# Moving a branch check and a buffer release inside a VectorE search round of a fused graph network kernel

**Profile.** How to read it: one execution, slowest core, us unless ns; L and a number is a source line. 1 busy time by engine, 2 the same in 40 slices (tenths; PEclk the granted TensorE clock), 3 DMA queues, 4 the chain that set the end, 5 groups by cost and what they waited for, 6 DMA issues and landing times.

```text
span 1571.3 us, 13653 instructions
## 1 busy us (share of the span) xinstructions
PE 1153.6 (73%) x4532; PEld 809.1 (51%) x4532; DVE 1224.6 (78%) x1946; ACT 560.8 (36%) x1244; POOL 236.2 (15%) x149
## 2 busy tenths in 40 slices
PE   3788798499673989990889288913950459999998
PEld 2456577377552745440545154502540347888887
DVE  2689868878786089997989898978969891677774
ACT  3455344145120357940577156710010024111110
POOL 0000010110110100200011021100120350444430
PEclk9889899799796999995999689966975689999999
DMA  5023111121100010210000001000020000122221
GB/s 161 1 94 108 68 68 38 44 68 38 61 8 4 11 57 7 94 67 34 34 34 34 34 30 39 34 34 0 27 81 0 25 0 1 57 91 86 70 87 37
DMA packets 22598, 73.22 MB, mean 47 GB/s; under 512 B 2896, under 2 KB 11024, under 8 KB 16368
## 3 DMA queue, kind: packets, MB, share of 16 engines
q1 hardware_dynamic: 16192, 60.86, 11.2%
q10 hardware_dynamic: 4608, 6.29, 1.1%
q0 software_dynamic: 1712, 5.12, 1.0%
HBM read 63.87 MB, written 8.39 MB: 46 GB/s over the span
## 4 chain that ended last, share of the span: by engine, by line
DVE 57%; PE 28%; issue 9%; ACT 3%; DVEq 1%; POOL 1%; DMA 1%; ACTq 0%; POOLq 0%
PE pM L1356 24%; DVE junk L862 18%; DVE low L902 5%; DVE top L904 5%; DVE low L958 4%; DVE nmax L840 3%; PE pL L1356 2%; DVE low L942 2%; PE pM L1466 1%; DVE low L956 1%; DVE em L967 1%; DVE em L931 1%; DVE junk L960 1%; DVE stats L801 1%; DVEq L1130 1%
## 5 line engine op out<-in xcount | busy, mean ns | idle before, releaser
L1466 PE MATMUL pM<-ident,em 128*128 128x128 f32 x448 | 67.4, 300 | 290.2 <-DVE dinv L1151 289.2
L1356 PE MATMUL pM<-g,adjb 128*128 128x512 f32 x512 | 222.9, 592 | 0.5 <-ACT g L592 0.5
L560 ACT ACTIVATE emt<-pM 128x512 f32<-128x512 f32 x128 | 70.5, 596 | 427.8 <-PE pM L1466 427.8
L1466 PEld LDWEIGHTS pM<-ident,em 128*128 128x128 f32 x448 | 58.5, 155 | 306.3 <-DVE dinv L1151 297.0
L862 DVE SCALAR_TENSOR_TENSOR junk<-ew,cur 128x2048 uint8<-128x2048 f32 x88 | 204.7, 2380 | 5.4 <-issue 4.6
L1356 PEld LDWEIGHTS pM<-g,adjb 128*128 128x128 f32 x512 | 97.1, 190 | 117.7 <-issue 115.8
L1356 PE MATMUL pM<-r,emt 128*128 128x256 f32 x512 | 128.3, 407 | 8.6 <-ACT emt L560 8.6
L1356 PE MATMUL pM<-xc,adjb 128*128 128x257 f32 x512 | 120.5, 389 | 7.2 <-ACT ew L502 4.9
L1356 PE MATMUL pM<-xc,emt 128*128 128x256 f32 x512 | 123.1, 395 | 3.4 <-ACT emt L560 2.4
L1356 PEld LDWEIGHTS pM<-r,emt 128*128 128x128 f32 x512 | 102.9, 205 | 31.5 <-issue 9.8
L1356 PE MATMUL pM<-r,adjb 128*128 128x258 f32 x512 | 114.2, 380 | 1.2 <-issue 1.0
(11 more groups left out here) (299 smaller groups left out, 1998.5 us busy)
## 6 DMA issues: line engine op xcount, KB each, us to landing
adjb<-in_adjt SPq DMA_DIRECT2D x48, 1024.0 KB, 4.8
pu_spill<-pub ACTq DMA_DIRECT2D x16, 256.0 KB, 2.2
pub<-pu_spill SPq DMA_DIRECT2D x16, 256.0 KB, 5.1
r<-in_x SPq DMA_DIRECT2D x1, 2048.0 KB, 8.8
z_spill<-aux POOLq DMA_DIRECT2D x16, 128.0 KB, 2.1
xc<-z_spill POOLq DMA_DIRECT2D x1, 2048.0 KB, 9.4
g<-in_x SPq DMA_DIRECT2D x1, 2048.0 KB, 10.7
out_x<-ew ACTq DMA_DIRECT2D x16, 128.0 KB, 1.7
```

Of the source, the lines that this page charges most:

```text
L560: act.activation(emt[:, 4 * c:4 * c + 4, :], pT[1 - c % 2][:, :], ACT.Copy).then_inc(s_et, 1)
L1356: return pe.matmul(out, lhs, rhs, start=(k == 0), stop=(k == n - 1))
L1466: ins = pe.transpose(pT[1 - c % 2][:, m * P:(m + 1) * P], columns(em_of(T), T, i), ident[:, :])
```

**Old kernel.**

- median of 3 runs: 1572.03 us (1570.68 to 1575.12)
- the profiled execution: 1573.1 us, span 1571.3 us
- VectorE (DVE) busy: 1224.6 us, 78%
- TensorE (PE) busy: 1153.6 us, 73%
- ScalarE (ACT) busy: 560.8 us, 36%
- GpSimd (POOL) busy: 236.2 us, 15%
- chain that ended last: VectorE 57%, TensorE 28%, issue 9%

**Reference program.**

```python
def _adj_from_feats(Xa, W1, W2, W3):
    Q = Xa @ W1
    K = Xa @ W3
    logits = Q @ W2 @ K.T / TAU
    idx = jnp.argsort(-logits, axis=1)
    vals = jnp.take_along_axis(logits, idx, axis=1)
    csum = jnp.cumsum(jax.nn.softmax(vals, axis=1), axis=1)
    k_i = jnp.sum(csum < P_NUC, axis=1) + 1
    ranks = jnp.arange(logits.shape[1])[None, :]
    keep_sorted = ranks < k_i[:, None]
    inv = jnp.argsort(idx, axis=1)
    keep = jnp.take_along_axis(keep_sorted, inv, axis=1)
    masked = jnp.where(keep, logits, -jnp.inf)
    return jax.nn.softmax(masked, axis=1)
...
for s in range(STEPS):
    A = _adj_from_feats(Xa, W1, W2, W3)
    Xf = Rf @ Xf
    Xb = Rb @ Xb
    Xa = A @ Xa
    Z = Z + (Xf @ U1[s] + Xb @ U2[s] + Xa @ U3[s])
```

**Modification.** In step 1 the check is passed to the first probe round that follows, where it stands behind the third of four passes, and the release follows that round. In step 0 the check, which stood behind the third pass, stands behind the fourth, ahead of the round's update; the release stays behind the round. NT is 16, and T is the number of the quad's first tile, so T > NT means step 1 here and T < NT step 0.

```diff
@@ probe(T, n, chain, meanwhile)
                 for t in range(T, T + n):
                     if len(passes) >= 2:
                         done(passes[-2])
-                    if meanwhile and len(passes) == 3:
+                    if meanwhile and T > NT and len(passes) == 3:
                         meanwhile(passes[-1])
                     passes.append(mark(dve.scalar_tensor_tensor(like_ew(junk[:, t % 2, :], t), ew_of(t), cur[:, col(t), 0:1], ew_of(t),
                                                                 ALU.is_ge, ALU.mult, accum_out=mass[:, col(t):col(t) + 1])))
+                if meanwhile and T < NT:
+                    meanwhile(passes[-1])
                 done(passes[-1])
@@ the loop over quads
                             keep_ranked_pair(k + h)
                             if more:
                                 row_max(T + G4 + 2 * h)
-                            check_pair(s, k + h)
+                            probe_round(s, T, half * h, lambda latest: check_pair(s, k + h, latest))
                         release_pair(s, k + h)
-                        if s == 1:
-                            probe_round(s, T, half * h)
-                        elif more:
+                        if s == 0 and more:
                             row_max(T + G4 + 2 * h)
```

**Forecast.** VectorE was taken to bound both steps' searches. From 1572 us, 9 us for step 1 and 8 us for step 0 were taken off, giving 1555 us, range 1544 to 1566, with a chance of 0.86 for faster.

**After the run.** Change in run time: -1.0%.

The changed kernel takes 1556.33 us (median of 4 runs, 1554.93 to 1558.03) against 1571.89 us of the kernel before, a ratio of 0.9895 with a 95% interval of 0.9878 to 0.9912: about 15.6 us faster. The forecast was 1555 us.

What follows compares the result with a forecast made beforehand.

Steps and rivals of the forecast that it cites:

- The idle time at a check can be covered by passes: Step 1's six checks: behind three passes of 2.35 us about 1.7 us stay open each, leaving 28 us of 38.3 saved.
- A later release makes VectorE wait some 7 us ahead of the first guess in two quads: Step 1: with the round moved ahead of the release only 50 us remain for ScalarE's evaluations, which take 56.3 us.
- It waits about 2.5 us for logits, in two quads: Step 1: VectorE waits for TensorE's logits behind the first pair; with the first-guess waits, 19 us are given back.
- Step 1 keeps about 9 us: Step 1's net gain: 28 us of idle time saved at six checks, 19 us given back through later releases.
- Step 0 saves 2.3 us at each of six checks, of which about 8 reach the end: Step 0: the check overlaps the fourth pass, 14 us over six pairs; TensorE carries the chain, so about 8 count.
- The way to the other side: Step 1: later releases delay TensorE, three quads each lose a 10.7 us round, branch unhidden: about 1582 us; slower given 0.05.

**Why the prediction was right, and where its terms were off.**

The prediction was that step 0's move would be worth 8 us and step 1's 9, and the time 1555 us. The kernel took 1556.33 us. Each part was measured alone: with only the check of step 0 moved the kernel took 1562.85 us (8 us faster), with only step 1's part 1562.23 us (9 us faster).

**The main cause** of the outcome is a saving at the checks, most of which step 1 gives back because its releases come a round later. VectorE stood idle at step 1's six checks for 38.3 us before and 10.2 us after, 28.1 us less; it then waited 15.1 us for ScalarE's evaluations ahead of two first guesses and 9.7 us for logits, together 24.8 us, where it had waited for neither. That the place of the release decides what comes back was shown in two ways. With check and release moved in step 1's last quad only, where no further quad waits for them, the kernel took 1547.66 us, and both new waits were gone. With the release put right behind the check, ahead of the round's fourth pass, it took 1545.11 us, and the waits for logits fell to 1.2 us. The waits ahead of the first guesses stayed there (13.4 us), but the way from quad 1's first guess to quad 3's took 336.8 us, against 348.9 in the changed kernel and 341.1 before the change.

Point by point:

- *The idle time at a check can be covered by passes.* Right. The prediction left 1.7 us open at each of six checks of step 1, 10.2 us in all, and 10.2 us were measured, though not evenly: 2.60, 0, 1.41, 1.57, 2.62 and 2.03 us, so that the sums agree to a tenth is luck. By the kernel's code the loads and the branch start only when the second pass has ended; where they take longer than the third pass the rest is idle.
- *A later release makes VectorE wait some 7 us ahead of the first guess in two quads.* The size was right, 7.16 and 7.97 us, but in part by luck. The prediction counted from the release of a quad's second pair: 56.3 us from there to ScalarE's last evaluation (56.4 by the trace), against 61.2 - 10.7 = 50.5 us until VectorE asks. That makes 5.8 us and not 7, and with it 16.6 us given back and not 19. And in the first of the two quads the wait did not hang on that release: the second pair was released at 807.52 us, and TensorE was busy with other work until 808.47 us. With the release put right behind the check the second pair was released 6.6 us sooner, and the wait was still 7.17 us. It was the release of the quad's first pair that set the first guess, 120 us behind it in both kernels. In the second of the two quads TensorE did wait for the second pair, for 4.0 us.
- *It waits about 2.5 us for logits, in two quads.* This term was mis-sized. The prediction counted the wait behind a quad's first pair only, 5 us in all; it came behind the second pair too, four waits of 3.25, 0.91, 2.99 and 2.58 us, 9.7 us in all. With the 15.1 us ahead of the first guesses 24.8 us were given back and not 19.
- *Step 1 keeps about 9 us.* With step 1's part alone it was 9 us; in the trace of the whole change it kept 7.0 (17.2 us won at its end, 10.2 at its start). Saved and lost idle time differ by only 3.3 us. Another 1.6 us came at the check behind the last quad (2.98 us of idle time before, 1.43 after), which the change doesn't touch, and 2.8 us from the passes of step 1's probes, which took 241.3 us instead of 244.1. Neither was forecast, and why the passes became shorter was not tested. The three make 7.7 us; the rest of the difference was not traced.
- *Step 0 saves 2.3 us at each of six checks, of which about 8 reach the end.* A little low. The idle time fell by 12.7 us (22.94 us to 10.26), 2.1 us at each, and step 1 began 10.2 us earlier, 0.8 us of which stood before the first changed check. So about three quarters went through.

That the sum came so close, 1555 against 1556.33 us, is in part luck: step 1 gave back 5.8 us more than forecast, and the shorter passes, the check behind the last quad and step 0 made up for it.

What the prediction did not see is the shape of step 1's loop, which explains why the last quad wins and the others lose. In the changed kernel a quad's first release is followed by 120 us of TensorE and ScalarE, then by VectorE's own stretch from the first guess to the next first release. In the kernel before, ScalarE was done 4.8 and 4.4 us ahead of the two first guesses; with this slack the idle time at a check stood on VectorE's path. Once the check is covered there is no slack, the 120 us rule, and everything between first guess and first release counts in full. The round that now stands there made that stretch 65.6 us instead of 58.3 in quad 1 and 39.2 instead of 32.2 in quad 2. From quad 1's first release to quad 2's the kernel before took 158.4 us and the changed one 159.3 us, from quad 2's to quad 3's 180.8 and 185.7 us. Behind quad 3 nothing of the kind follows, and there the two covered checks (18.8 us of idle time before, 4.7 after) stay won.

The way to the other side that the prediction named, a branch left open and a whole round lost in each of three quads with 1582 us, did not come: every check was left open for less time than before, and of the two second pairs that another quad follows TensorE waited for one only, for 4.0 us. Nor does its figure follow from its terms: three rounds of 10.7 us on top of 1572 - 8 us make 1596 us.

**What to carry to other kernels.**

To hide a check is one thing and to move the release that depends on it another: put work between the flags and the branch, but hand on the buffer right behind the branch, not at the end of the work that hid it (1545.11 against 1556.33 us here). Before a release is moved back, measure on the trace the time from it to the next thing that its own engine needs from the others; where that slack is shorter than the work moved ahead of it (4.8 us against a round of 10.7 us here), the saving comes back as a new wait. The last turn of a loop has nobody behind it, so a move can pay there and cost elsewhere (1547.66 us when made in the last turn only).

**What the runs showed of the hardware.**

The time behind the branch of a check, from the end of its compare to the next operation of VectorE, differed by a factor of ten within one run of the kernel before, with nothing to wait for that the profile shows. The chain in order of time shows it at three checks of step 1 whose branch goes the same way, past the corrections; the columns are start, us and what:

```profile
967.70 0.48 issue
...
901.71 3.25 issue
...
1145.42 5.75 issue
```

The view of the DMA queues of the same run shows what moved in each of these stretches (queue and kind, then packets, MB, share). From 967.0 to 968.2 us it lists no packet at all. From 901.7 to 905.0 us it lists one packet of a queue of the kind "instruction", and from 1145.4 to 1151.2 us also one, beside many packets of data:

```profile
q14 instruction: 1, 0.01, 1.0%
...
q1 hardware_dynamic: 1264, 1.28, 69.6%
q14 instruction: 1, 0.01, 0.4%
```

The long stretches go with an instruction packet and the short one with none. The Trainium skill, page "Runtime: NRT & Kernel Launch", section "Instruction fetch mechanics", states that a taken branch whose target isn't in the current window of two pages forces a fetch by DMA before execution can go on; the packets agree with it. Narrower windows of the same view place the packet at 903.0 us in the middle stretch, 1.3 us behind the compare, and at 1149.1 us in the longest, 3.7 us behind it, when the data of the other queue had almost all been moved. In both VectorE went on about 2 us behind the packet. The longest stretch is longer because its one packet came later. That the packets are the cause, and that the data held one of them up, was read from these traces alone and was not tried by moving the branch's target or the data.

The same check, that of quad 1's second pair, took 5.66 us of idle time in the kernel with step 0's part alone and 8.41 us in the one with step 1's move in the last quad only, though both leave it ahead of the round. Such scatter of some microseconds between kernels is why only sums over the six checks are compared above.
